# Four 64x64 matrix exponentials: from one half of the partitions to two

**Profile.** The page is one execution under the profiler, slowest core; times in us unless marked ns, Lnnn a source line. Parts: engine busy times, 40 slices in busy tenths (PEclk is TensorE's granted clock), DMA queues, the critical chain, the costliest instruction groups (busy, mean ns, idle before and its releaser), DMA issues.

```text
span 718.6 us, 11122 instructions
## 1 busy us (share of the span) xinstructions
PE 517.5 (72%) x3506; PEld 314.4 (44%) x3506; DVE 458.8 (64%) x1413; ACT 319.1 (44%) x454; POOL 272.2 (38%) x654
## 2 busy tenths in 40 slices
PE   2594779664735747559858967976996768987866
PEld 2360321432413424236635744653673446565544
DVE  7415495878888877775566575666767576464431
ACT  0212422452633626437746826945682742533402
POOL 6100133657555666554433542552345331010100
PEclk9965555675866757768987967986896785686966
DMA  7235121620200202001000200110020011000000
GB/s 201 92 102 151 38 57 25 185 69 24 75 14 9 68 1 62 15 26 51 1 1 1 68 8 0 28 49 1 1 75 2 0 43 34 1 2 0 2 25 8
DMA packets 47451, 29.04 MB, mean 40 GB/s; under 512 B 6004, under 2 KB 45462, under 8 KB 47268
## 3 DMA queue, kind: packets, MB, share of 16 engines
q1 hardware_dynamic: 47394, 28.34, 13.8%
HBM read 22.28 MB, written 5.94 MB: 39 GB/s over the span
## 4 chain that ended last, share of the span: by engine, by line
PE 45%; DVE 23%; issue 16%; POOL 9%; ACT 4%; SPq 1%; DMA 1%; POOLq 0%; DVEq 0%; ACTq 0%
PE A L1848 10%; PE D L1871 7%; PE O L1694 3%; DVE nm L1147 3%; PE D L1655 3%; PE A L1853 2%; DVE sc L1157 2%; DVE xh L1081 2%; PE D L1781 2%; DVE vb L1349 2%; PE D L1883 2%; DVE Pt L1213 2%; PE D L1607 2%; DVE cut L1034 2%; PE A L1680 1%
## 5 line engine op out<-in xcount | busy, mean ns | idle before, releaser
L945 ACT ACTIVATE PT<-A 128x1024 f32<-128x1024 f32 x96 | 98.1, 1022 | 90.3 <-PE A L1680 90.0
L1848 PE MATMUL A<-h2T,W 128*128 128x256 f32 (+1 forms) x240 | 96.2, 496 | 1.6 <-ACT h2F L916 1.2
L875 ACT CAST sc<-D 128x512 bf16<-128x512 f32 x96 | 55.7, 584 | 77.7 <-PE D L1655 77.6
L1655 PE MATMUL D<-KS,QS 54*128 54x256 bf16 x384 | 45.6, 320 | 55.3 <-DVE nm L1147 49.7
L751 POOL TENSOR_SCALAR qsc<-vb 64x1 f32<-64x1 f32 x64 | 19.3, 302 | 171.9 <-DVE vb L1349 171.9
L1147 DVE TENSOR_REDUCE nm<-D 128x2 bf16<-128x512 f32 x96 | 66.3, 691 | 26.6 <-PE D L1655 25.8
L1694 PE MATMUL O<-PT,V 128*32 128x256 f32 x768 | 68.9, 482 | 7.0 <-DVE ob L1178 5.8
L705 POOL TENSOR_TENSOR rstd<-ve,mhalf 128x2 f32<-128x2 f32 x24 | 16.7, 697 | 130.8 <-DVE ve L1073 130.8
L1848 PEld LDWEIGHTS A<-h2T,W 128*128 128x128 f32 (+1 forms) x240 | 44.7, 234 | 26.2 <-issue 22.1
L1655 PEld LDWEIGHTS D<-KS,QS 54*128 54x128 bf16 x384 | 14.5, 100 | 82.8 <-issue 51.7
L905 ACT ACTIVATE G<-A 128x1024 f32<-128x1024 f32 (+1 forms) x48 | 33.6, 701 | 34.3 <-PE A L1853 33.4
(11 more groups left out here) (268 smaller groups left out, 1102.5 us busy)
## 6 DMA issues: line engine op xcount, KB each, us to landing
parts_scratch<-parts SPq DMA_DIRECT2D x36, 144.0 KB
QS<-parts_scratch SPq DMA_DIRECT2D x144, 36.0 KB
KS<-parts_scratch SPq DMA_DIRECT2D x144, 36.0 KB
W<-in_L_cond_w_dram SPq DMA_DIRECT2D x10, 288.0 KB
gates<-gates_scratch SPq DMA_DIRECT2D x3, 576.0 KB, 5.6
W<-in_L_cond_W_dram SPq DMA_DIRECT2D x1, 1134.0 KB
WF<-in_L_cond_w_dram SPq DMA_DIRECT2D x5, 216.0 KB
x<-in_x_dram SPq DMA_DIRECT2D x4, 144.0 KB, 2.6
```

Source lines behind the costliest of these rows:

```text
L875: release(nc.scalar.copy(sc[:, h // 2, :, :], D(name)[:, :].rearrange("p (n k) -> p n k", n=NT)), name)
L945: release(nc.scalar.activation(PT[:, n % NPT, :, :], A(name)[:, :, :], ACT.Exp, scale=SCALE), name)
L1655: last = mm(d[e][:, k * T:(k + 1) * T], QS[i][rows, h // 2, k * P:(k + 1) * P], KS[i][rows, h // 2, :], start=True, stop=True)
L1848: mm(o, W1[L][:, e, c * P:c * P + rows], h2T[:, :], start=True, stop=False)
```

**Starting point.**

- median of 3 runs: 718.87 us (718.76 to 722.0)
- profiled execution: 720.3 us, its span 718.6 us
- mean granted TensorE clock: 0.741 of full speed
- TensorE matmul busy: 517.5 us (72%)
- VectorE busy: 458.8 us (64%)
- ScalarE busy: 319.1 us (44%)
- GpSimd busy: 272.2 us (38%)
- 583 to 671 us (15 of the 16 squarings), TensorE: busy 72.44 us, granted clock 0.69
- the same stretch, VectorE, ScalarE, GpSimd: busy 46.67, 31.82, 11.00 us

**Task.**

```python
def _rotation(cond, W, b):
    v = silu(cond) @ W.T + b                      # 4 x 2016
    iu, ju = triu_indices(64, k=1)
    A = zeros((4, 64, 64)).at[:, iu, ju].set(v).at[:, ju, iu].set(-v)
    return expm(A)                                # four skew 64x64 matrices

U, _ = qr(P)                                      # 144 x 64
R = _rotation(cond, W, b)
z = einsum('btn,nd->btd', x, U)
z_rot = einsum('btd,bde->bte', z, R)
x_rot = x + einsum('btd,nd->btn', z_rot - z, U)   # = x (I + U (R - I) U^T)
```

**Patch.** Matrices 0 and 1 lie in partitions 0 to 63, matrices 2 and 3 in partitions 64 to 127, so a partition holds half as many elements. The products of the two halves alternate: one reads partitions 0 to 63 and writes PSUM partitions 0 to 63, the next does the same with 64 to 127. The upper triangle still arrives in partitions 0 to 63, and `ut` now forms Up minus its transpose by two products for each matrix in place of one transpose. `uu` is computed twice, once for each half, and `gm` is one job in place of two. GpSimd fills two more constants, two stacked identities and a negative one.

```diff
-    U_JOBS = [[("gm", 0), ("gm", 1)], [("m", 0), ("m", 1)], [("m", 2), ("m", 3)]]
+    U_JOBS = [[("gm",)], [("m", 0), ("m", 1)], [("m", 2), ("m", 3)]]
+    BH = B // 2
+    HALVES = (slice(0, DR), slice(DR, 2 * DR))
...
-        Z = sb("Z", [DR, 2 * B, DR])
-        ones = sb("ones", [DR, DR])
+        Z = sb("Z", [P, 2 * BH, DR])
+        ones = sb("ones", [P, DR])
+        id2 = sb("id2", [P, DR])
+        nident = sb("nident", [DR, DR])
...
+            link(nc.gpsimd.memset(id2[:, :], 0.0))
+            for first in (0, DR):
+                link(nc.gpsimd.affine_select(out=id2[:, :], in_=id2[:, :], compare_op=ALU.not_equal, fill=1.0,
+                                             base=-first, pattern=[[-1, DR]], channel_multiplier=1))
+            link(nc.gpsimd.memset(nident[:, :], 0.0))
+            nc.gpsimd.affine_select(out=nident[:, :], in_=nident[:, :], compare_op=ALU.not_equal, fill=-1.0,
+                                    base=0, pattern=[[-1, DR]], channel_multiplier=1).then_inc(id2_set, 1)
...
-                    release(nc.vector.tensor_tensor(Ask[:, :, :], Up[:, :, :],
-                                                    d[:, 0:256].rearrange("p (b j) -> p b j", b=B), ALU.subtract),
-                            name)
+                    release(nc.vector.tensor_copy(Ask[:, :, :],
+                                                  d[:, 0:BH * DR].rearrange("p (b j) -> p b j", b=BH)), name)
...
                     release(nc.vector.copy_predicated(
                         Z[:, :, :],
-                        needu[:, k, :, :].rearrange("p s b -> p (s b)").unsqueeze(2).to_broadcast([DR, 2 * B, DR]),
-                        d.rearrange("p (b j) -> p b j", j=DR)), name)
+                        needu[:, k, :, :].rearrange("p s b -> p (s b)").unsqueeze(2).to_broadcast([P, 2 * BH, DR]),
+                        d[:, 0:2 * BH * DR].rearrange("p (b j) -> p b j", j=DR)), name)
...
                 if kind == "ut":
-                    for b in range(B):
-                        last = nc.tensor.transpose(dd[:, b * DR:(b + 1) * DR], Up[:, b, :], ident[0:DR, 0:DR])
+                    for k in range(BH):
+                        for h, rows in enumerate(HALVES):
+                            o = d[rows, k * DR:(k + 1) * DR]
+                            mm(o, ident[0:DR, 0:DR], Up[:, BH * h + k, :], start=True, stop=False)
+                            last = mm(o, Up[:, BH * h + k, :], nident[:, :], start=False, stop=True)
...
                 elif kind == "tay":
-                    for b in range(B):
-                        last = mm(dd[:, b * DR:(b + 1) * DR], X[:, b, :], E0[:, b, :], start=True, stop=True)
+                    for k in range(BH):
+                        for rows in HALVES:
+                            last = mm(d[rows, k * DR:(k + 1) * DR], X[rows, k, :], E0[rows, k, :],
+                                      start=True, stop=True)
...
                 elif kind == "sq":
-                    for b in range(2 * B):
-                        last = mm(dd[:, b * DR:(b + 1) * DR], Z[:, (b + B) % (2 * B), :], Z[:, b, :],
-                                  start=True, stop=True)
+                    for k in range(2 * BH):
+                        for rows in HALVES:
+                            last = mm(d[rows, k * DR:(k + 1) * DR], Z[rows, (k + BH) % (2 * BH), :], Z[rows, k, :],
+                                      start=True, stop=True)
...
                 elif kind == "uu":
-                    last = mm(dd[:, 0:C], Vq[:, 0:DR], Kq[:, :], start=True, stop=True)
+                    for rows in HALVES:
+                        last = mm(d[rows, 0:C], Vq[:, 0:DR], Kq[:, :], start=True, stop=True)
                 elif kind == "gm":
-                    for j in range(2):
-                        last = mm(dd[:, j * C:(j + 1) * C], FmI[:, 2 * name[1] + j, :], Ut[:, :],
-                                  start=True, stop=True)
+                    for k in range(BH):
+                        for rows in HALVES:
+                            last = mm(d[rows, k * C:(k + 1) * C], FmI[rows, k, :], Ut[rows, :],
+                                      start=True, stop=True)
                 elif kind == "m":
-                    mm(d[:, 0:C], Ut[:, 0:P], Gm[:, name[1], :], start=True, stop=True)
-                    last = mm(d[0:CR, C:2 * C], Ut[:, P:C], Gm[:, name[1], :], start=True, stop=True)
+                    rows, k = HALVES[name[1] // BH], name[1] % BH
+                    mm(d[:, 0:C], Ut[rows, 0:P], Gm[rows, k, :], start=True, stop=True)
+                    last = mm(d[0:CR, C:2 * C], Ut[rows, P:C], Gm[rows, k, :], start=True, stop=True)
```

More of the change, by code:

```diff
@@ L321, in cond_sequence_kernel @@
         Up = sb("Up", [DR, B, DR])
[L322 to L330, removed]
+        Ask = sb("Ask", [P, BH, DR])
+        fr = sb("fr", [P, BH])
+        frb = sb("frb", [P, BH])
+        thr = sb("thr", [P, SQUARINGS])
+        need = sb("need", [P, BH, SQUARINGS])
+        needu = sb("needu", [P, SQUARINGS, 2, BH], U32)
+        fac = sb("fac", [P, BH, SQUARINGS])
+        X = sb("X", [P, BH, DR])
+        E0 = sb("E0", [P, BH, DR])
         Asq = E0
-        Z = sb("Z", [DR, 2 * B, DR])
-        ones = sb("ones", [DR, DR])
+        Z = sb("Z", [P, 2 * BH, DR])
+        ones = sb("ones", [P, DR])
+        id2 = sb("id2", [P, DR])
+        nident = sb("nident", [DR, DR])
         Pt = sb("Pt", [DR, C])
@@ L348, in cond_sequence_kernel @@
         Kq = reuse(DR, C)
-        Ut = reuse(DR, C)
-        FmI = sb("FmI", [DR, B, DR])
-        Gm = W1[1][0:DR, 0, :].rearrange("p (b c) -> p b c", b=B)
+        Ut = reuse(P, C)
+        FmI = sb("FmI", [P, BH, DR])
+        Gm = W1[1][:, 0, 0:BH * C].rearrange("p (b c) -> p b c", b=BH)
         M = Wqkv[:, :, :].rearrange("p l n -> p (l n)")[:, 0:B * C].rearrange("p (b c) -> p b c", b=B)
@@ L423, in cond_sequence_kernel @@
         thr_set = sem("thr_set")
+        id2_set = sem("id2_set")
         up_in = sem("up_in")
@@ L1191, in _ @@
             WTrv = WTr[0:CR, :].rearrange("c (p t) -> c t p", t=16)
-            idb = ident[0:DR, 0:DR].unsqueeze(1).to_broadcast([DR, B, DR])
+            idb = id2[:, :].unsqueeze(1).to_broadcast([P, BH, DR])
             def skew_vectors(name):
@@ L1218, in exponential @@
                 kind = name[0]
-                d = D(name)[0:DR, :]
+                d = D(name)
                 if kind == "ut":
                     written(dve, name)
-                    release(nc.vector.tensor_tensor(Ask[:, :, :], Up[:, :, :],
-                                                    d[:, 0:256].rearrange("p (b j) -> p b j", b=B), ALU.subtract),
-                            name)
+                    release(nc.vector.tensor_copy(Ask[:, :, :],
+                                                  d[:, 0:BH * DR].rearrange("p (b j) -> p b j", b=BH)), name)
                     used(dve, name)
+                    dve.wait_ge(id2_set, 1)
                     link(nc.vector.tensor_tensor(Asq[:, :, :], Ask[:, :, :], Ask[:, :, :], ALU.mult))
@@ L1230, in exponential @@
                     written(dve, name)
-                    release(nc.vector.tensor_copy(frb[:, :], d[:, 0:B]), name)
+                    release(nc.vector.tensor_copy(frb[:, :], d[:, 0:BH]), name)
                     used(dve, name)
@@ L1234, in exponential @@
                     link(nc.vector.tensor_tensor(need[:, :, :],
-                                                 frb[:, :].unsqueeze(2).to_broadcast([DR, B, SQUARINGS]),
-                                                 thr[:, :].unsqueeze(1).to_broadcast([DR, B, SQUARINGS]), ALU.is_gt))
+                                                 frb[:, :].unsqueeze(2).to_broadcast([P, BH, SQUARINGS]),
+                                                 thr[:, :].unsqueeze(1).to_broadcast([P, BH, SQUARINGS]), ALU.is_gt))
                     for s in range(2):
@@ L1243, in exponential @@
                         n //= 2
-                    nc.vector.tensor_tensor(X[:, :, :], Ask[:, :, :], fac[:, :, 0:1].to_broadcast([DR, B, DR]),
+                    nc.vector.tensor_tensor(X[:, :, :], Ask[:, :, :], fac[:, :, 0:1].to_broadcast([P, BH, DR]),
                                             ALU.mult).then_inc(X_done, 1)
@@ L1250, in exponential @@
                     k = name[1]
-                    dst = Z[:, 0:B, :] if k == TAYLOR - 2 else E0[:, :, :]
+                    dst = Z[:, 0:BH, :] if k == TAYLOR - 2 else E0[:, :, :]
                     written(dve, name)
                     release(nc.vector.scalar_tensor_tensor(
-                        dst, d[:, 0:B * DR].rearrange("p (b j) -> p b j", b=B), -1.0 / (TAYLOR - 1 - k), idb,
+                        dst, d[:, 0:BH * DR].rearrange("p (b j) -> p b j", b=BH), -1.0 / (TAYLOR - 1 - k), idb,
                         ALU.mult, ALU.add), name)
@@ L1257, in exponential @@
                     written(dve, name)
```

(48 more changed lines are left out.)

**Estimate beforehand.** TensorE was taken as tightest, busy 72.4 of 88 us around the squarings. Savings of 6.2 (squarings), 2.1 (selection) and about 1, less about 0.5, made 8.8 us; 7 were counted, giving 711.8 us, range 705 to 718.

**After the run.** Faster: a run takes 2.6% less time than it did.

The changed kernel took 700.55 us (median of 4 runs, 699.95 to 700.95) beside 718.82 us for the kernel before: a ratio of 0.9744, interval 0.9719 to 0.9769, 18.3 us less.

A forecast was written before the change was run, and what follows sets the result against it.

The forecast's parts named there:

- How long a squaring takes: Last matrix squarings on TensorE: alternating halves overlap, 1.89 to 1.05 us at low, 1.09 to 0.65 at full clock; 6.2 us.
- The evidence used: Scores and value products: 384 records (123 us) fill 45.6 us, 768 (370 us) fill 68.9, suggesting neighbours run side by side.
- The selection: VectorE behind the squarings: 256 instead of 512 elements a partition, 0.42 us against 0.72; 2.1 us off 5.0.
- How much of it counts: Stretch 583 to 671 us: chain of waits gives squarings 16.7% (14.7 us), selection 5.7% (5.0 us); savings taken from these.
- the way to a slower kernel: Squaring stretch: thinner TensorE work granted clock 0.60, not 0.69, stretching 72 us by 11, about 723 us; chance of slower 0.08.
- The smaller terms: Taylor and rotation products give about 1 us; the first step takes about 0.5 back.
- the heavier first step: First step of the matrix work: 16 products for four transposes, taking about 0.5 us back.
- The 1.8 us taken off for waits: Squaring stretch: 23.5% of the chain has no named wait, so of 8.8 us gain only 7 was counted.
- The constants on GpSimd: Early in the kernel: some 1.2 us of constants, counted as nothing because the chain runs through a DMA and the modulation products.

**Why the prediction was wrong: TensorE's clock, left out of the sum.**

The forecast was 711.8 us, range 705 to 718, for a time that came out at 700.55: a gain of 7 us forecast, 18.3 measured. The main cause of the gain is the one that was forecast. The matrices' products in opposite halves of the array overlap (16 records in 0.68 us in place of 1.14 at the full clock), and VectorE's selection works on half as many elements. Where both kernels have the same clock, this took 0.52 us off each stretch from one squaring to the next, 8.3 us for all 16 (an estimate from seven stretches). The unit with the last Taylor products, treated the same way, became 3.2 us shorter, with the clock at 0.84 for 0.79. About 7 us more went with a higher clock of TensorE between the first and the last squaring: 4.25 of them are one fall of the clock that the same kernel takes in some executions and not in others, and some 3 are in the other stretches. The changed kernel run once more took 706.36 us beside 719.16 before, so with the fall the gain is 12.8 us. That time lies within the range, though its gain is nearly twice the 7 us forecast: some 3 us of it go with the clock and 3.2 are the Taylor unit's.

- **How long a squaring takes.** Forecast 1.05 us at the low and 0.65 at the full clock, from 1.89 and 1.09 on the chain of waits. Measured pieces are 1.07 and 0.61 to 0.70. The evidence used, other groups whose summed durations exceed their busy time, was sound. The Trainium skill's page "TensorEngine Tiling (Array Packing)", section "Key Properties", says that different tiles of the array can load weights and multiply in parallel; this trace agrees, 16 records in 0.68 us in place of 1.14.
- **The selection.** Forecast 0.42 us for 0.72; measured 0.44 for 0.72.
- **How much of it counts.** The prediction weighed the savings with their share of the chain of waits (14.7 of the squarings' 25.0 us, 5.0 of the selection's 11.5), to 8.3 us. That holds: at an equal clock 0.52 of the 0.74 to 1.12 us by which product and selection became shorter reached the time of a stretch, 8.3 us for 16. That the two figures are the same is partly luck, since single stretches range from 0.27 to 0.85 us. Undoing one thing at a time agrees with about half: with the selection made 0.33 us longer again, the stretches at an equal clock lost 0.16.
- **The clock. This step failed.** The sum had no term for TensorE's clock; the clock stood only in the way to a slower kernel, as a lower clock for thinner work, 0.60 in place of 0.69. In the two units that hold the squarings it was 0.65 and 0.73 before and 0.72 and 1.00 after. From the first squaring to the last 15.0 us were gained where 7.8 are the gain at an equal clock, so the clock's part was 7.2 us, as much as the whole gain forecast and more than the 6.8 us from the forecast to the lower end of its range. In the repetition of the changed kernel the clock was 0.72 and 0.74; of the three units that the Taylor products and squarings fill, the first two were as long as in the first series to 0.01 us, and the fall in the third alone cost 4.25 us. The rest of the difference between the two profiled executions, 1.3 us, arose ahead of the changed part and 1.1 us behind it. The trace of before showed the clock below 1.00 in each of these units (0.79, 0.65, 0.73); the range should have reached lower for the case that one of them goes.
- **The smaller terms.** Taylor and rotation products were put at "about 1 us", less 0.5 for the heavier first step, with no row behind them; the unit with the last Taylor products was 3.2 us shorter, part of it at a higher clock, which no run separates. The first step has eight products, not 16, in 16 records; its two groups are busy 0.6 us each, the transposes before 0.4. The 1.8 us taken off for waits that would surface elsewhere did come back, behind the squarings: from there to the end the changed kernel took 46.1 and, repeated, 47.2 us, before 44.6. But it was TensorE that worked longer there, 30.9 and 31.8 us for 29.5 with the same 151 records, at a clock of 0.71 and 0.70 for 0.73, and hardly a wait.
- **The constants on GpSimd.** Counted as nothing: in the traces no loss at the start appears that goes with the change; the first transposition of the attention output starts at 113.8 us and, repeated, at 113.3, before 114.7.

What stays open is what makes the clock fall in one execution and not in the other. It is not the work alone, since the same kernel did both, with the same records and the same busy time up to the fall; three executions of the repetition took 706.1 to 706.7 us, one 699.95. A kernel with products added in an earlier wait (708.7 us), and one with only the last eight selections lengthened (708.2 us), had the fall in their profiled executions too, so which course comes may hang on small things, but with 4 executions a kernel I can't say that an edit makes it likelier. Open too is how much of the clock's other 3 us is a consequence of the shorter squarings: with the products issued half by half and the selection as long as before, both at once (712.4 us), the clock stayed at 0.75 and 0.76 in the two squaring units, above the 0.65 and 0.73 before. The Trainium skill, "TensorE: Matmul & The Clock Gate", Part 1, says that the number of matmuls at the low clock at a kernel's start differs between runs of the same kernel; here the traces show such a difference late in the kernel, a granted clock of 0.74 and 1.00 over the same work. It puts the penalty of a ramp at under 1% of a typical span; here one fall cost 4.25 us of 705, 0.6%.

**What to carry to other kernels.**

Small float32 products whose operands fill half the partitions gain by being dealt out over both halves and alternated: the records stay as many, but neighbours overlap, and the engine that empties PSUM sees half the elements. When pricing a link that other work surrounds, its share of the chain of waits was a fair weight here: 8.3 us forecast, 8.3 estimated at an equal clock. Price the clock in both directions: look in the trace of before for falls of TensorE's clock in the stretch that will change, and let the range hold the case that one of them goes. And before a small edit's loss is read as its price, run the unedited kernel again beside it: here about 6 of the 9 to 10 us "lost" lay between two courses of the unedited kernel.

**What the runs showed of the hardware that was not expected.**

- The same kernel has two courses, about 700 and about 706 us, that differ mainly by one fall of TensorE's granted clock from 1.00 to 0.50 near 632 us after equal work (62 records and 3.34 or 3.35 us of TensorE in the 5 us ahead). By their times the first series held only the one (699.95 to 700.95), the second one of it and three of the other.
- Issuing the products half by half did not undo the overlap: 16 records still took 0.96 us at the full and 1.60 us at the low clock, against 1.14 and 1.96 with all in one half. With only one change of half inside the 16 records some 0.2 to 0.35 us stay saved.
- Filling 2.7 of 5.9 us of TensorE's wait with products did not keep the clock from falling in the rest of the wait.
